# A global maximum for the FFN's scale: two small matmuls and a VectorE maximum in place of GpSimd's operation across partitions

**Profile.** The page is one execution under the profiler, slowest core; times in us unless marked ns, Lnnn a source line. Parts: engine busy times, 40 slices in busy tenths (PEclk is TensorE's granted clock), DMA queues, the critical chain, the costliest instruction groups (busy, mean ns, idle before and its releaser), DMA issues.

```text
span 885.7 us, 13630 instructions
## 1 busy us (share of the span) xinstructions
PE 615.2 (69%) x3255; PEld 314.0 (35%) x3255; DVE 815.5 (92%) x1161; ACT 790.2 (89%) x1868; POOL 185.9 (21%) x243
## 2 busy tenths in 40 slices
PE   5666999999985567666576666756667566666764
PEld 4555887788762112112121221212112121121211
DVE  6754999899997699999999999999999999999996
ACT  3773887787786699999999999999999999999997
POOL 4412544544551210101101011010110101101010
PEclk9987999999997555555555555555555555555555
DMA  6000104131142200000000000000000000000000
GB/s 173 1 1 1 28 16 62 27 50 25 43 64 62 37 9 19 2 21 3 18 12 9 21 0 21 12 9 21 0 21 12 9 21 0 21 12 9 21 0 6
DMA packets 58191, 19.84 MB, mean 22 GB/s; under 512 B 48183, under 2 KB 57788, under 8 KB 58044
## 3 DMA queue, kind: packets, MB, share of 16 engines
q1 hardware_dynamic: 58172, 19.62, 10.5%
HBM read 13.84 MB, written 5.77 MB: 22 GB/s over the span
## 4 chain that ended last, share of the span: by engine, by line
ACT 49%; issue 29%; PE 10%; DVE 7%; DMA 2%; SPq 1%; ACTq 1%; POOL 1%; DVEq 0%; POOLq 0%
ACT ps L578 33%; ACT sp L560 9%; DVE lnm L855 4%; PE ps L1182 2%; PE ps L1153 2%; PE ps L1165 2%; ACT xkT L668 2%; DMA kst<-scr_k 1%; PE ps L1134 1%; ACT pTs L475 1%; PE ps L1203 1%; DVE yTs L727 1%; ACT vs L475 1%; DVE st L699 1%; ACT sp L499 1%
## 5 line engine op out<-in xcount | busy, mean ns | idle before, releaser
L855 DVE TENSOR_REDUCE lnm<-ps 128x1024 f32 (+1 forms) x512 | 586.8, 1213 | 11.5 <-PE ps L1203 11.4
L578 ACT ACTIVATE ps<-ps,lnm 128x1024 f32<-128x1024 f32 x512 | 557.5, 1091 | 11.2 <-DVE lnm L855 7.8
L1203 PE MATMUL ps<-kst,xnT 48*128 48x512 bf16 x1024 | 302.2, 603 | 179.6 <-ACT ps L578 170.5
L1203 PEld LDWEIGHTS ps<-kst,xnT 48*128 48x128 bf16 x1024 | 52.1, 101 | 410.1 <-ACT ps L578 375.0
L444 POOL TENSOR_TENSOR fT<-fT,lnm 128x32 f32<-128x32 f32 x16 | 3.9, 246 | 471.0 <-ACT ps L578 471.0
L578 ACT ACTIVATION_READ_ACCUMULATOR ps<-ps,lnm (+1 forms) x512 | 102.3, 200 | 0.0
L560 ACT ACTIVATE sp<-sp,z 128x128 f32<-128x128 f32 x256 | 98.9, 393 | 1.9 <-DVE z L834 1.7
L405 POOL TENSOR_TENSOR sp<-sp,z 128x512 f32<-128x512 f32 x64 | 65.3, 1041 | 117.2 <-DVE z L843 117.2
L1304 PE MATMUL ps<-xkT 128*128 128x128 f32 x128 | 39.1, 461 | 15.5 <-ACT ps L578 15.5
L560 ACT ACTIVATION_READ_ACCUMULATOR sp<-sp,z 128x1 f32 x256 | 49.4, 193 | 0.0
L341 POOL TENSOR_TENSOR fT<-fT,cst 128x16 f32<-128x16 f32 x15 | 43.6, 2908 | 1.2
(11 more groups left out here) (158 smaller groups left out, 666.8 us busy)
## 6 DMA issues: line engine op xcount, KB each, us to landing
xnT<-scr_q SPq DMA_DIRECT2D x64, 96.0 KB, 2.4
scr_k<-parts SPq DMA_DIRECT2D x16, 96.0 KB, 1.9
scr_q<-parts SPq DMA_DIRECT2D x16, 96.0 KB, 2.0
kst<-scr_k SPq DMA_DIRECT2D x4, 384.0 KB
xs<-in_L_attn_x SPq DMA_DIRECT2D x4, 256.0 KB, 3.2
biasm<-in_alibi SPq DMA_DIRECT2D x1, 1024.0 KB, 5.3
scr_q<-parts SPq DMA_DIRECT2D x16, 64.0 KB, 1.8
kst<-scr_k SPq DMA_DIRECT2D x4, 256.0 KB
```

Source lines behind the costliest of these rows:

```text
L578: act.activation(bank(b, 2), bank(b, 2), ACT.Exp, bias=col(lnm), accum_out=col(lz)).then_inc(l_slots, 1)
L855: dve.tensor_reduce(lnm[:, bass.ds(t, 1), i:i + 1].rearrange("p a b -> p (a b)"), bank(b, 2), AX.X, ALU.max, negate=True).then_inc(l_max, 1)
L1203: last = pe.matmul(ps[:, b + n, :], qst[r:r + ROWS, h, :], kst[r:r + ROWS, c, h, :], start=True, stop=True)
```

**Timings so far.**

- median of 3 runs: 886.16 us (885.91 to 888.07)
- the profiled execution's own time: 887.55 us
- its span: 885.7 us
- VectorE busy: 815.5 us (92%)
- ScalarE busy: 790.2 us (89%)
- TensorE busy (matmul): 615.2 us (69%)
- GpSimd busy: 185.9 us (21%)

**Task.**

```
xn = layernorm(x); x = x + attn0(xn) + ffn0(xn)      # attn0: 16 heads, window of 64 keys
def ffn0(x):
    xn = (x - mean(x)) * rsqrt(var(x) + 1e-3) * ln_gamma + ln_beta
    beta = mean(abs(weight))
    w_q = clip(round(weight / (beta + 1e-5)), -1, 1)
    gamma = max(abs(xn))                              # one number for the whole input
    xq = clip(xn * 128 / gamma, -128 + 1e-5, 128 - 1e-5)
    return (xq @ w_q) * (gamma * beta / 128)
xn = layernorm(x); x = x + attn1(xn) + expert_ffn(xn) # attn1: all 2048 keys, 16 heads
```

**Modification.** The column of maxima goes through TensorE against the identity, which lays it out as a row of 128 in PSUM; VectorE takes the maximum of that row into one element; a second matmul with a row of ones copies that element to all 128 partitions, in PSUM, where VectorE's scale computation reads it. GpSimd's operation is gone. On TensorE both matmuls stand in step 1, the first after the small sums of the prologue, the second between the first half of tile 0's values and the transposes of its second half; VectorE's maximum stands ahead of the ternary weights in step 1.

```diff
 # GpSimd, step(t, u)
                 if has(t):
                     normalize(1)
-                if isinstance(t, int) and t == 0:
-
-                    pool.wait_ge(amax_ready, NQ + 1)
-                    pool.partition_all_reduce(fsc[:, 6:7], fsc[:, 5:6], P, RMAX).then_inc(gmax_ready, 1)
-
...
 # VectorE
             def ffn_scales():
 
-                dve.wait_ge(gmax_ready, 1)
-                dve.reciprocal(fsc[:, 7:8], fsc[:, 6:7]).then_inc(fsc_ready, 1)
-                dve.tensor_scalar(fsc[:, 13:14], fsc[:, 6:7], 1.0 / 128.0, None, ALU.mult).then_inc(fsc_ready, 1)
+                dve.wait_ge(gmax_pe, 2)
+                dve.reciprocal(fsc[:, 7:8], ps[:, 7, P:P + 1]).then_inc(fsc_ready, 1)
+                dve.tensor_scalar(fsc[:, 13:14], ps[:, 7, P:P + 1], 1.0 / 128.0, None, ALU.mult).then_inc(fsc_ready, 1)
...
+            def global_max():
+
+                dve.wait_ge(gmax_pe, 1)
+                dve.tensor_reduce(fsc[0:1, 6:7], ps[0:1, 7, 0:P], AX.X, ALU.max).then_inc(gmax_ready, 1)
...
                 if isinstance(t, int) and t == 1:
+                    global_max()
                     ternary()
...
 # TensorE
+            def maxima_to_row():
+
+                pe.wait_ge(amax_ready, NQ + 1)
+                pe.matmul(ps[0:1, 7, 0:P], fsc[:, 5:6], ident[:], start=True, stop=True).then_inc(gmax_pe, 1)
+
+            def max_to_partitions():
+
+                pe.wait_ge(gmax_ready, 1)
+                pe.matmul(ps[:, 7, P:P + 1], ones[0:1, :], fsc[0:1, 6:7], start=True, stop=True).then_inc(gmax_pe, 1)
...
                     if isinstance(t, int) and t == 1:
                         over_rms(NQ - 1)
                         sums_to_partitions()
+                        maxima_to_row()
...
                 if has(t, 1):
                     values(t - 1, v, 0)
+                if isinstance(t, int) and t == 1:
+                    max_to_partitions()
```

More of the change, by code:

```diff
@@ L11 @@
 AX = mybir.AxisListType
-RMAX = bass.bass_isa.ReduceOp.max
 P = 128
@@ L165, in two_layers @@
             sem("wqk_scaled"), sem("first_masked"))
+        gmax_pe = sem("gmax_pe")
         win_ready, ffx_ready = sem("win_ready"), sem("ffx_ready")
```

**Forecast.** The prediction took GpSimd to bound the kernel, through a wait of TensorE; -8.4 us of waiting plus 0.25 us of added work, near -8.1, took 886.2 to 878.0 us, range 876.0 to 880.6.

**Outcome.** Change in run time: -1.1%.

| | before | after |
|---|---|---|
| median, device us | 886.50 (885.91 to 888.07, 4 runs) | 876.55 (875.63 to 877.52, 4 runs) |
| span of the profiled execution, us | 885.7 | 873.8 |
| its own time, us | 887.55 | 875.63 |

The ratio of after to before is 0.9886, with a 95% interval of 0.9874 to 0.9899: 9.95 us less. Engines are as busy as they were (VectorE 815.8 us, ScalarE 790.1, TensorE 614.3, GpSimd 185.5), so most of the time came out of waits.

What follows compares the result with a forecast made beforehand.

Steps and rivals of the forecast that it cites:

- The two idle stretches around the operation belong to it, and go with it: GpSimd's partition operation: 5.48 us ahead and 6.95 behind are its own; without it the window copy ends near 61.2 us.
- the prediction's strongest case for no gain: On GpSimd, whatever runs next meets both idle stretches; only 0.38 us goes, time 885.8 us; within 0.3% was given 0.04.
- The projection would then wait for the bias addition alone, 8.4 us earlier, less 0.25 us for the added work: Third tile's projection on TensorE: starts near 65.7 us, not 74.08; added VectorE maximum about 0.23 us, matmuls in idle time.
- All behind the projection moves by the same amount: Third tile, after TensorE's projection: ScalarE gets its values at 71.2 us instead of 79.61, 8.4 us earlier.
- The shift reaches the end: Later tiles, chained through TensorE and ScalarE: the shift of near 8.1 us carries to the end, 886.2 to 878.0 us.

**Why the prediction came near and was short of the gain.**

The measured gain was 9.95 us (by the interval 9.0 to 11.2), with 8.1 predicted; the time, 876.55 us, lay in the range of 876.0 to 880.6, near its lower end. The main cause is that GpSimd's operation across partitions held GpSimd for some 12.8 us, not for the 0.38 us of its own row, and that the third tile's window copy, and behind it TensorE's projection, waited for GpSimd. With the operation put back in its old place in the changed kernel, its result read by nobody, the kernel took 886.14 us: all of the gain was lost again.

- *The two idle stretches around the operation belong to it, and go with it.* Right. In the profile of before the chain of waits had 5.48 us of "issue" ahead of the operation and 6.95 behind it. Without the operation the window copy followed the normalization at 59.45 us with no gap. With the unread operation back, 5.49 and 6.73 us were back; with it moved to another place in GpSimd's order, the stretches went along (5.59 and 7.57 us). So they were not met by whatever GpSimd ran next, which was the prediction's strongest case for no gain. Nor is the stretch behind the operation work on its result, since VectorE read that result in the kernel before at 67.38 us, 6.3 us ahead of the window copy at 73.64:

```profile
67.38 0.15 DVE L792 RECIPROCAL fsc<-fsc 128x1 f32<-128x1 f32 x1
```

- *The projection would then wait for the bias addition alone, 8.4 us earlier, less 0.25 us for the added work.* Right in kind and near in size. It waited 1.28 us for that addition. Against the run with the unread operation, which has the same code otherwise, it started 8.01 us earlier. The added VectorE maximum took 0.27 us and each of the two matmuls 0.38, and little of that reached the path (VectorE's scaling of the ternary weights behind the maximum also took 0.97 us and not 1.16): from the second tile's projection of keys and values to the end of its bias addition it was 13.31 us before (52.30 to 65.61) and 13.40 after (51.04 to 64.44), 0.1 us more.
- *All behind the projection moves by the same amount.* Here the sum missed a term: it moved each piece with the length that it had before. The 16 matmuls of the projection took 3.79 us before, behind 9.61 us in which TensorE did nothing, and 2.02 us after, behind 1.28. The granted clock of these stretches was 0.50 (1.2 GHz) and 1.00 (2.4 GHz). From the projection's start to the scores of the same tile it was 8.33 us before, 7.99 with the unread operation put back, and 6.04 after: 1.95 to 2.3 us that the prediction left out. In the kernel before, with the wait as it was but filled with 34 unread matmuls, the projection took 2.05 us and the scores came 2.5 us earlier; the kernel as a whole gained 1.4 us of it (ratio 0.9986, interval 0.9977 to 0.9995), and in the profiled execution further falls of the clock around the change of layers took back 1.8 us; whether that holds for the other executions is open. The range held the time by its width, not by a term for this. The trace of before already showed both lengths for projections of the same size, of the first and of the second tile:

```profile
35.73 2.02 PE L1134 MATMUL ps<-xqf,wqT 128*128 128x128 f32 x16 [1.63 <-DVE yTs L727]
...
48.98 3.48 PE L1134 MATMUL ps<-xqf,wqT 128*128 128x128 f32 x16
```

  The second has no wait just ahead of it, and its granted clock (48 to 52 us) was 0.50: the wait ahead does not tell the length by itself.

- *The shift reaches the end.* Right. From the scores of the third tile to the end of the span it was 803.3 us before and 803.2 after.

The sum that the runs bear out: 8.0 us of waiting and 1.95 us of slower TensorE behind the wait make 9.96 at the third tile's scores and 10.0 at the end of the span, between the changed kernel and the same kernel with the unread operation. The spans of the two profiles of before and after differ by more, 11.9 us; 1.26 us of that arose ahead of the change's place (the second tile's keys and values were projected at 52.30 us before, and at 51.04 after and 51.11 with the unread operation), where the code is the same.

The Trainium skill, GPSIMD Engine Reference, section 2.1 (Instruction dispatch), says that GpSimd's kernels can be loaded at run time and that the first call of a freshly loaded one pays about 6 us that no instruction in the profile shows. The traces agree in size for the stretch ahead of the operation, 5.48 to 5.79 us in all runs that have it; that it is such a load, no run here shows. The 6.6 to 7.6 us behind it come on top here. The Trainium skill, TensorE: Matmul & The Clock Gate, part 1, says that the array's clock is gated by how busy the array has been, at 1.2 GHz when idle and 2.4 GHz when busy; the granted clock of 0.50 behind the 9.61 us of waiting agrees.

**What to carry to other kernels.**

Price a GpSimd operation of another kind by the gap from the instruction ahead of it to the one behind it, not by its own row: 0.38 us stood for 12.8 here, it was paid once for two such operations in succession, and most of it did not show where neither a copy nor a normalization behind it was waited for soon (878.10 us with the unread operation in such a place, 876.55 without it). Read GpSimd's program order before calling a place idle; a small copy that TensorE needs may stand in the same queue. Where a change takes away a long wait of TensorE, look at the granted clock of the matmuls behind it, and price the gain with the length that they have elsewhere in the same trace at the higher clock as well (2.02 us here, against 3.79).

**What the runs showed of the hardware.**

- The change of kind on GpSimd cost both ways, 5.5 to 5.8 us in and 6.6 to 7.6 us out, and the way out was paid by the next ordinary instruction: the window copy in one run, a normalization in another. In the profile a configuration record of the queue (MODIFY_POOL_CONFIG) stands at either end, at 60.7 us with the operation and at 66.6 us with the copy behind it:

```profile
L424 POOLq MODIFY_POOL_CONFIG  x2: 11/11/11, 60.7 to 60.7; - x2
```

```profile
L374 POOLq MODIFY_POOL_CONFIG  x2: 83/83/83, 66.6 to 66.6; - x2
```
